# A four-layer network on one core: TensorE's attention program written out without a loop, and three orders changed in the projection stage

## Chip, cores and metric

One core of one Trainium2 chip runs the whole network in one launch. The time is the device time of one execution, in microseconds (us); three executions of the kernel before took 2825.42 to 2828.26, median 2827.91.

## What is computed

The input `x` has 64 sequences of 32 tokens (2048 rows) of 512 numbers, float32. Four layers are added to it, each of them a conditional mixing followed by a low-rank network. The change touches the fourth layer's attention:

```
q = x @ Wq.T   (32 heads of 128)      k, v = x @ Wk.T, x @ Wv.T   (8 heads of 128)
q, k = rmsnorm(q) * w, rmsnorm(k) * w ; rope at position cache_len + token
k_all = [k_cache[block_table] (512 rows), k (32 rows)] ; v_all the same
probs = softmax(q @ k_all.T / sqrt(128), rows beyond cache_len masked)
out   = (probs @ v_all) @ Wo.T
```

Each key and value head serves four query heads. Products are made in float16 with a high and a low part of each operand: three matmuls (high x high, high x low, low x high) for one product, which the helper `mm3` issues (lines 105 to 107).

## The kernel before

The program is written engine by engine: each engine has its own instruction stream, and streams meet in semaphores only (`wait_ge`, `then_inc`). There is no scheduler; the order in the text is the order on the engine. Stages follow each other: splitting of weights (`early_weights`), layers 0 to 2 (`early_layers`), the projections of layer 3 (`project`), its attention (`attention`), and the last network (`last_ffn`). Loops on the chip are written `Fori`; a Python `for` is written out.

**`project`** makes q, k and v for 16 tiles of 128 rows in 4 passes (`HP`, a pass has 8 query heads and 2 key/value heads), so 64 rounds `n`. The first two rounds are written out, the others stand in one `Fori` per pass, two rounds in its body; `rounds` does this for every engine but SyncE and TensorE, which have the same form. A round has three units `x`: keys and values (x = 0), and two units of four query heads. For each unit:
- TensorE: `unit` (12 matmuls of 512 columns, L105 to L107), then `turn` (L1093), the transposes, in float32, of an older unit, four units back: at x = 0 queries of round n-2, at x = 1 keys of round n-1, at x = 2 queries of round n-1. A `turn` waits until VectorE has taken the low part (`ev_lo`) of the one two before it, whose bank it reuses.
- ScalarE: `squares` per head (L966), at x = 0 the values' high part (L973; it waits for the store of round n-2's values), then `evac`, the high part of the transposed older unit (L982 keys, L986 queries).
- GpSimd: `power_of` (L935, L937), the reciprocal root of the norm, and `add` (L943), which sums the two halves of the rotation of the unit before.
- VectorE: at x = 0 the values' low part (L1057), `rope`, three instructions per head (L1037 to L1039), which wait for the power, and `evac`, the low part of the older unit (L1047 keys KNA, L1049 queries QTA), in that order.
- SyncE: loads the weights of a pass in six pieces of 512 KB into one of two slots (`load_w`, L889): passes 0 and 1 at the start, pass hp+1 at the start of pass hp for hp = 1 and 2. In every round it stores values (L897), keys (L902), and queries (L906). TensorE's first unit waits for all six pieces of pass 0 (L1073).

**`attention`** works through 16 tiles of 4 sequences x 8 key heads, 32 steps a tile (512 steps in all). Every engine but SyncE goes through `tiles` (L1161): tile 0 and tile 15 written out, tiles 1 to 14 in a `Fori`. A step t of TensorE (`step`, L1509) is `score` for step t+3 (3 matmuls, L105 to L107, KT), `turn` (4 transposes, L1464), `weigh` for step t-1 (12 matmuls, PT and V), at t % 8 = 0 or 4 the products with the sequence's own new keys and values, at t % 4 = 3 `turn_new` (L1470), and from step 2 on the output product of the tile before in pieces (`write_out`, WO). At step 31 of tiles 1 to 15 ScalarE also evacuates the output row of the tile before (L1313) and sends it (L1315). VectorE takes the maximum (L1355), the reciprocal (L1361) and the low part of the probabilities (L1366), ScalarE the exponential (L1288) and the high part (L1296), GpSimd normalises (L1259) and gathers the values (L1252), SyncE loads keys (L1190).

In the loop, the tile number is a register, so the values waited for are computed by instructions of TensorE's sequencer:

```
def tiles(eng, step):
    for t in range(T):
        step(0, t, True, False)
    with eng.Fori(1, NT - 1) as n:
        for t in range(T):
            step(n, t, False, False)
    for t in range(T):
        step(NT - 1, t, False, True)
```

Of the kernel before, what the change touches and what calls it, by code (L numbers as in the profile page):

```python
# [18 lines left out]
ALU = mybir.AluOpType  # L19
ACT = mybir.ActivationFunctionType  # L20
AX = mybir.AxisListType
ds = bass.ds
# [16 lines left out]
HP = HK // 2  # L39
# [92 lines left out]
def early_weights(nc, a, dram, res, w, banks, halves):  # L132
# [9 lines left out]
    with ExitStack() as ctx:  # L142
# [3 lines left out]
        def sem(name):  # L146
            return ctx.enter_context(nc.semaphore(name))
# [35 lines left out]
        bt_out, angle, trig, packed = sem("bt_out"), sem("angle"), sem("trig"), sem("packed")  # L183
# [13 lines left out]
        with nc.Block() as block:  # L197
# [72 lines left out]
            def _(dve):  # L270
# [12 lines left out]
                dve.tensor_copy(idf[:, :, :], idi[:, :, :]).then_inc(packed, 1)  # L283
                dve.wait_ge(packed, 1)
                dve.scalar_tensor_tensor(id2[:, :, :], idf[:, :, 1::2], float(PAGES), idf[:, :, 0::2], ALU.mult, ALU.add).then_inc(packed, 1)
                dve.wait_ge(packed, 2)
                dve.scalar_tensor_tensor(res["ids4"][:, :], id2[:, :, 1], float(PAGES ** 2), id2[:, :, 0], ALU.mult, ALU.add).then_inc(packed, 1)
# [541 lines left out]
def project(nc, a, dram, res, banks):  # L829
# [8 lines left out]
    with ExitStack() as ctx:  # L838
# [20 lines left out]
        names = ("const_in w_in0 w_in1 proj sq vh_hi vh_lo var_ok pw roped added turned ev_hi ev_lo "  # L859
                 "tab_ok power_ok q_out0 q_out1 k_out0 k_out1 v_out0 v_out1").split()  # L860
        s = {n: ctx.enter_context(nc.semaphore("p_" + n)) for n in names}
        w_in, q_out, k_out, v_out = ([s[n + "0"], s[n + "1"]] for n in ("w_in", "q_out", "k_out", "v_out"))
        NW = WA // CH
# [18 lines left out]
        with nc.Block() as block:  # L882
            @block.sync
            def _(sp):
                def load_w(hp):
                    if hp >= 2:
                        sp.wait_ge(s["proj"], 3 * NT * (hp - 1))
                    for i in list(range(WQ_COLS // CH, NW)) + list(range(WQ_COLS // CH)):
                        sp.dma_start(W3[:, hp % 2, :, i * CH:(i + 1) * CH],  # L889
                                     dram["w3"][hp * (W3_COLS // CH) + i, :, :].rearrange("p (h c) -> p h c", h=2)).then_inc(w_in[hp % 2], 16)  # L890
# [64 lines left out]
            def _(act):  # L955
# [46 lines left out]
                rounds(act, each, flush)  # L1002

            @block.vector
            def _(dve):
# [47 lines left out]
                def each(n, i, hp, g, first):  # L1053
                    for x, (n2, i2, x2, real) in enumerate(late_units(n, i, first)):
                        if x == 0:
# [4 lines left out]
                        if real:  # L1060
                            evac(n2, i2, x2)
# [7 lines left out]
            def _(pe):  # L1069
                def unit(n, i, x, hp, g, first):  # L1070
                    bank = banks[i * 3 + x]
                    if x == 0 and hp == 0 and first and i == 0:
                        pe.wait_ge(w_in[0], 16 * NW)  # L1073
# [34 lines left out]
                for hp in range(HP):  # L1108
                    if hp >= 1:
                        pe.wait_ge(w_in[hp % 2], 16 * NW * (hp // 2 + 1))  # L1110
# [6 lines left out]
def attention(nc, a, dram, res, banks):  # L1117
# [11 lines left out]
    with ExitStack() as ctx:  # L1129
# [50 lines left out]
        with nc.Block() as block:  # L1180
# [253 lines left out]
            def _(pe):  # L1434
# [62 lines left out]
                def write_out(n, q):  # L1497

                    if q == 0:
                        pe.wait_ge(s["o_lo"], n * (T // QU) + T // QU)  # L1500
                        if not isinstance(n, int) or n == 0:
                            pe.wait_ge(s["wo_in"], 16 * NWO)
                        pe.wait_ge(s["y_ev"], n + 1)
                    last = mm3(pe, WB[:, :], lambda h: OT[:, ds(n % 2, 1), h, q, :].rearrange("p o t -> p (o t)"),
# [25 lines left out]
                tiles(pe, step)  # L1530
# [279 lines left out]
```

## Time and profile before

| | |
|---|---|
| median of 3 executions | 2827.91 us |
| the profiled execution, and its span | 2827.06 us, 2825.3 us |
| TensorE busy | 2461.1 us (87%), 20588 matmuls |
| VectorE, ScalarE, GpSimd busy | 1937.1, 1535.4, 1351.6 us |
| stages, us from the start of the span | `project` 575 to 1245, `attention` to 2740, `last_ffn` to the end |
| mean granted TensorE clock | 0.952 of full speed |
| DMA | 510.89 MB, 181 GB/s over the span |

A line of the profile's list of groups or of the timeline names the engine, the line of the program, the operation and its operands; "PE" is TensorE, "PEld" its weight load, "DVE" VectorE, "ACT" ScalarE, "POOL" GpSimd, "SPq" and "ACTq" the issuing of transfers. In brackets stands how long the engine had been idle before the instruction, and which instruction of which engine ended that.

### The profile page before, as it was taken

Reading aid. Unit: us, or ns where it says so; the run is one execution under the profiler, and the core shown is the slowest. Engines: PE = TensorE matmul, PEld = TensorE weight load, DVE = VectorE, ACT = ScalarE, POOL = GpSimd, SP = SyncE. Lnnn points to the kernel's source line nnn. Section 1 sums busy time; section 2 is a strip of 40 time slices with the busy share of each in tenths; the row PEclk is TensorE's granted clock in tenths of the full one; section 3 lists DMA queues with packets and bytes.
Section 4 is the critical chain, followed back from the end, with each engine's and each line's share of the span. In section 5 each row is a group of like instructions: output and inputs, shape, how many; then the busy total and the mean of one; then the engine's idle time right before and its main releaser. Section 6 shows DMA issues by size and latency. Waiting matters only on the chain. (4 is left out here: it accounts for less than half of the span.)

```text
span 2825.3 us, 72073 instructions
## 1 busy us (share of the span) xinstructions
PE 2461.1 (87%) x20588; PEld 1585.6 (56%) x20588; DVE 1937.1 (69%) x5450; ACT 1535.4 (54%) x4281; POOL 1351.6 (48%) x1607
## 2 busy tenths in 40 slices
PE   0778787879899899947999999999999999999987
PEld 0443434334444444425777777777766777777754
DVE  5756665678788788846766766676666766776734
ACT  4535454445455455526666666566655666666633
POOL 5110101046666566645655555555555555655523
PEclk8889999989999999978999999999999999999998
DMA  4545354543322322258766666676666666676715
GB/s 170 193 143 199 126 206 143 193 150 83 117 78 80 118 81 78 78 185 298 237 221 225 238 211 224 224 235 216 219 220 218 217 211 219 228 239 213 243 60 195
DMA packets 371038, 510.89 MB, mean 181 GB/s; under 512 B 38115, under 2 KB 284323, under 8 KB 370084
## 3 DMA queue, kind: packets, MB, share of 16 engines
q1 hardware_dynamic: 329828, 364.98, 39.2%
q0 software_dynamic: 38720, 138.96, 14.5%
q10 hardware_dynamic: 2304, 4.20, 0.4%
q8 instruction: 150, 2.46, 0.4%
q14 instruction: 36, 0.29, 0.0%
HBM read 406.28 MB, written 101.71 MB: 180 GB/s over the span
## 5 line engine op out<-in xcount | busy, mean ns | idle before, releaser
L1259 POOL TENSOR_TENSOR SS<-SS,st 128x544 f32<-128x544 f32 x512 | 559.8, 1093 | 592.6 <-DVE st L1361 586.1
L1296 ACT ACTIVATE PT<-bank 128x512 f16<-128x512 f32 x512 | 305.1, 596 | 473.0 <-PE bank L1464 472.4
L1366 DVE SCALAR_TENSOR_TENSOR PT<-bank,PT 128x512 f16<-128x512 f32 x512 | 353.7, 691 | 123.6 <-ACT PT L1296 121.4
L1288 ACT ACTIVATE SS<-SS,st 128x544 f32<-128x544 f32 x512 | 383.6, 749 | 16.7
L1355 DVE CUSTOM_DVE_ANT_0 SS<-bank,MK,mnew 128x512 f32<-128x512 f32 x512 | 375.0, 732 | 18.5 <-PE bank L107 18.2
L105 PE MATMUL bank<-PT,V 128*128 128x128 f16 x2048 | 374.9, 221 | 0.9 <-DVE PT L1366 0.7
L106 PE MATMUL bank<-PT,V 128*128 128x128 f16 x2048 | 374.8, 221 | 0.0
L107 PE MATMUL bank<-PT,V 128*128 128x128 f16 x2048 | 374.6, 221 | 0.0
L966 ACT ACTIVATE junk<-bank 128x128 f32<-128x128 f32 x640 | 177.4, 277 | 271.3 <-PE bank L107 168.4
L1464 PEld LDWEIGHTS bank<-identf,SS 128*128 128x128 f32 x2048 | 256.3, 142 | 112.3 <-POOL SS L1259 18.1
L1464 PE MATMUL bank<-identf,SS 128*128 128x128 f32 x2048 | 313.0, 276 | 4.0 <-POOL SS L1259 3.9
L105 PE MATMUL bank<-W,x3T 128*128 128x512 f16 x768 | 293.4, 382 | 14.0 <-DMA W<-w_split 14.0
L106 PE MATMUL bank<-W,x3T 128*128 128x512 f16 x768 | 293.1, 382 | 0.0
L107 PE MATMUL bank<-W,x3T 128*128 128x512 f16 x768 | 292.7, 381 | 0.0
L1037 DVE SCALAR_TENSOR_TENSOR TT<-bank,rstd,tab 128x128 f32<-128x128 f32 x640 | 218.2, 341 | 92.6 <-PE bank L1093 85.9
L1252 POOL DMA_INDIRECT V<-v_split,ic x256 | 253.5, 990 | 41.5 <-issue 15.4
L1361 DVE RECIPROCAL st<-st 128x1 f32<-128x1 f32 x512 | 83.4, 163 | 263.4 <-PE bank L107 256.7
L105 PE MATMUL bank<-KT,QT 128*128 128x512 f16 x512 | 196.7, 384 | 64.7 <-issue 47.9
L943 POOL TENSOR_TENSOR TT<-TT,T 128x512 f32<-128x512 f32 (+1 forms) x192 | 208.8, 1087 | 55.1 <-DVE T L1039 51.9
L106 PEld LDWEIGHTS bank<-PT,V 128*128 128x128 f16 x2048 | 202.5, 99 | 6.3
L105 PEld LDWEIGHTS bank<-PT,V 128*128 128x128 f16 x2048 | 202.5, 99 | 1.9 <-issue 0.8
L107 PEld LDWEIGHTS bank<-PT,V 128*128 128x128 f16 x2048 | 202.4, 99 | 0.0
(272 smaller groups left out, 6000.8 us busy)
## 6 DMA issues: line engine op xcount, KB each, us to landing
KT<-kt_split SPq DMA_DIRECT2D x1024, 128.0 KB
bg_raw<-in_bulk SPq DMA_DIRECT2D x74, 512.0 KB, 3.8
qt_split<-QTA SPq DMA_DIRECT2D x256, 128.0 KB, 2.2
QT<-qt_split SPq DMA_DIRECT2D x64, 512.0 KB, 5.1
w_split<-bg_split SPq DMA_DIRECT2D x40, 512.0 KB, 2.9
W<-w_split SPq DMA_DIRECT2D x24, 512.0 KB, 7.6
kt_split<-bg_split SPq DMA_DIRECT2D x16, 512.0 KB, 3.1
v_split<-bg_split SPq DMA_DIRECT2D x16, 512.0 KB, 2.8
```

Of the source, the lines that this page charges most:

```text
L105: pe.matmul(psum, left(0), right(0), start=first, stop=False, skip_group_check=True)
L106: pe.matmul(psum, left(0), right(1), start=False, stop=False, skip_group_check=True)
L107: return pe.matmul(psum, left(1), right(0), start=False, stop=last, skip_group_check=True)
L943: pool.tensor_tensor(TT[:, i, x, 0:c], TT[:, i, x, 0:c], T2[:, x, 0:c], ALU.add).then_inc(s["added"], 1)
L1037: dve.scalar_tensor_tensor(t1[:, h, :], src, r, cos, ALU.mult, ALU.mult)
L1252: pool.indirect_dma_start(V[:, slot, c, :, :].rearrange("p h d -> p (h d)"), None, dram["v"], bass.IndirectOffsetOnAxis(ic[:, slot, c:c + ...
L1259: pool.tensor_tensor(SS[:, x, :], SS[:, x, :], st[:, x, 2:3].to_broadcast([P, CL + S]), ALU.mult).then_inc(s["norm"], 1)
L1288: act.activation(SS[:, x, :], SS[:, x, :], ACT.Exp, bias=st[:, x, 3:4], accum_out=st[:, x, 1:2]).then_inc(s["exp"], 1)
L1296: act.activation(PT[:, t % 2, 0, :], PTB[t % 2][:, :], ACT.Copy, scale=PSC).then_inc(s["pt_hi"], 1)
L1355: dve.tensor_tensor_reduce(cached(x), SB[t % 2][:, :], MK[:, (t // J) % 2, :], 1.0, mnew[:, (t // QU) % 2, t % QU:t % QU + 1], ALU.add, AL ...
L1366: dve.scalar_tensor_tensor(PT[:, t % 2, 1, :], PTB[t % 2][:, :], PSC, PT[:, t % 2, 0, :], ALU.mult, ALU.subtract).then_inc(s["pt_lo"], 1)
L1464: last = pe.transpose(PTB[t % 2][:, c * P:(c + 1) * P], cached(x)[:, c * P:(c + 1) * P], res["identf"][:, :])
```

## The change

TensorE's `attention` program is 512 steps in a row, without `Fori`; every wait is for a constant. The other engines keep `tiles`. In `project`, VectorE does `evac` of the older unit ahead of the values' low part and of `rope`. SyncE loads the weights of passes 0 and 1 only; ScalarE issues those of passes 2 and 3, between its loops. The key and value pieces of pass 0 get a semaphore of their own, and TensorE's first unit waits for these two pieces, its second for the four query pieces. In `early_weights` three small integer instructions count on another semaphore.

```diff
@@ early_weights
-                dve.tensor_copy(idf[:, :, :], idi[:, :, :]).then_inc(packed, 1)
-                dve.wait_ge(packed, 1)
+                dve.tensor_copy(idf[:, :, :], idi[:, :, :]).then_inc(ints, 1)
+                dve.wait_ge(ints, 9)
...
@@ project
-        def rounds(eng, each, flush):
+        def rounds(eng, each, flush, begin=None):
...
             for hp in range(HP):
+                if begin and hp >= 1:
+                    begin(hp)
                 with eng.Fori(1 if hp == 0 else 0, NT // 2) as k:
...
                 def load_w(hp):
-                    if hp >= 2:
-                        sp.wait_ge(s["proj"], 3 * NT * (hp - 1))
                     for i in list(range(WQ_COLS // CH, NW)) + list(range(WQ_COLS // CH)):
                         sp.dma_start(W3[:, hp % 2, :, i * CH:(i + 1) * CH],
-                                     ...).then_inc(w_in[hp % 2], 16)
+                                     ...).then_inc(s["wkv_in"] if hp == 0 and i >= NQW else w_in[hp % 2], 16)
...
                 for hp in range(HP):
-                    if hp >= 1 and hp + 1 < HP:
-                        load_w(hp + 1)
...
+                def begin(hp):
+
+                    if hp + 1 < HP:
+                        act.wait_ge(s["proj"], 3 * NT * hp)
+                        for i in list(range(WQ_COLS // CH, NW)) + list(range(WQ_COLS // CH)):
+                            act.dma_start(W3[:, (hp + 1) % 2, :, i * CH:(i + 1) * CH],
+                                          ...).then_inc(w_in[(hp + 1) % 2], 16)
+                rounds(act, each, flush, begin)
...
                 def each(n, i, hp, g, first):
                     for x, (n2, i2, x2, real) in enumerate(late_units(n, i, first)):
+                        if real:
+                            evac(n2, i2, x2)
                         if x == 0:
                             dve.wait_ge(s["vh_hi"], n + 1)
...
                         rope(n, i, x, g, first)
-                        if real:
-                            evac(n2, i2, x2)
...
-                    if x == 0 and hp == 0 and first and i == 0:
-                        pe.wait_ge(w_in[0], 16 * NW)
+                    if hp == 0 and first and i == 0 and x < 2:
+                        pe.wait_ge(*((s["wkv_in"], 16 * (NW - NQW)) if x == 0 else (w_in[0], 16 * NQW)))
@@ attention, TensorE
-                tiles(pe, step)
+                for n in range(NT):
+                    for t in range(T):
+                        step(n, t, n == 0, n == NT - 1)
```

The first place is TensorE's order at the border of two loop tiles. In an operand list, KT are cached keys, SS scores, PT probabilities, V values. Before, the end of the loop's body:

```order
L107 MATMUL bank<-PT,V 128x128
L1468 REGISTER_ALU
L1470 MATMUL bank<-identf,SS 128x128 x2
L1165 REGISTER_ALU
L1165 COMPARE_AND_BRANCH
```

and now, between tiles 1 and 2:

```order
L107 MATMUL bank<-PT,V 128x128
L1477 MATMUL bank<-identf,SS 128x128 x2
L105 MATMUL bank<-KT,QT 128x512
L106 MATMUL bank<-KT,QT 128x512
L107 MATMUL bank<-KT,QT 128x512
```

The branch and the register arithmetic are gone; the next tile's score product follows the transposes directly. TensorE's program has 14189 rows instead of 3809.

The second place is VectorE's order around unit x = 1 in `project`'s loop. Before, the last head of `rope`, then the older unit's keys, then unit x = 2:

```order
L1037 SCALAR_TENSOR_TENSOR TT<-bank,rstd,tab 128x128
L1038 SCALAR_TENSOR_TENSOR T<-bank,rstd,tab 128x64
L1039 SCALAR_TENSOR_TENSOR T<-bank,rstd,tab 128x64
L1045 ISA
L1047 TENSOR_TENSOR KNA<-bank,KNA 128x256
L1030 REGISTER_ALU
```

and now:

```order
L1052 ISA
L1054 TENSOR_TENSOR KNA<-bank,KNA 128x256
L1037 REGISTER_ALU
L1039 REGISTER_ALU
L1041 REGISTER_ALU
L1044 ISA
L1044 SCALAR_TENSOR_TENSOR TT<-bank,rstd,tab 128x128
```

The keys' low part moved ahead of the four heads of unit x = 1, so it no longer waits for their rotation.

The third place is ScalarE's order at the change from one pass to the next, now:

```order
L985 ACTIVATE QTA<-bank 128x4x4x32
L876 REGISTER_ALU
L876 COMPARE_AND_BRANCH
L1007 DMA W<-w_split 128x2x1024 x6
L876 UNCONDITIONAL_BRANCH
L876 ISA
```

The six loads stand between the two loops, ahead of the next pass's first squares. In SyncE's program the same six rows (L889) stood before the next pass's first store of values and are gone.

## Rows read from the trace of the kernel before

**Rows 1.** Waits of TensorE in the attention loop, 1340 to 2638 us.

```profile
PE bank L105 <- issue: 47.9, 13, 5.4
```

**Rows 2.** Timeline of TensorE at the end of tile 2 (start, duration, instruction).

```profile
1536.26 0.39 PE L1470 MATMUL bank<-identf,SS 128*128 128x128 f32 x2
1539.89 0.44 PE L105 MATMUL bank<-KT,QT 128*128 128x512 f16 x1 [3.25 <-issue]
```

**Rows 3.** Windows: tile 1, tiles 2 to 13, tile 14; busy times, PEclk, DMA share, GB/s.

```profile
1358.54:1448.61 90.07, 86.71 (x914) 64.47 (x912) 63.57 (x167) 57.70 (x149) 52.12 (x56) 1.00 0.73 244
1448.61:2549.50 1100.89, 1056.36 (x10945) 786.92 (x10945) 750.83 (x1980) 678.07 (x1740) 625.61 (x672) 0.98 0.66 222
2549.50:2637.50 88.00, 88.00 (x912) 65.94 (x913) 61.56 (x164) 54.58 (x140) 51.92 (x56) 0.98 0.66 220
```

**Rows 4.** Timeline of TensorE: the third group of transposes of tile 1 and of tile 15.

```profile
1363.74 0.44 PE L1464 MATMUL bank<-identf,SS 128*128 128x128 f32 x2
...
2643.55 0.66 PE L1464 MATMUL bank<-identf,SS 128*128 128x128 f32 x4 [0.37 <-POOL SS L1259]
```

**Rows 5.** Timeline of ScalarE: first instruction of tile 3, and of tile 15.

```profile
1538.55 0.20 ACT L1286 ACTIVATE st<-st 128x1 f32<-128x1 f32 x1 [1.00 <-ACT Yrow L1313]
...
2639.28 0.20 ACT L1286 ACTIVATE st<-st 128x1 f32<-128x1 f32 x1 [0.70 <-DVE st L1355]
```

**Rows 6.** DMA queues, 2549.5 to 2720 us: packets, MB, share of 16 engines.

```profile
q8 instruction: 15, 0.25, 0.6%
```

**Rows 7.** Waits of TensorE in the projection stage, 600 to 1245 us.

```profile
PE bank L1093 <- DVE KNA L1047: 39.6, 61, 3.3
...
PE bank L1093 <- DVE QTA L1049: 17.3, 3, 7.7
```

**Rows 8.** Timeline of TensorE in one round of the projections.

```profile
1080.20 0.38 PE L105 MATMUL bank<-W,x3T 128*128 128x512 f16 x1
...
1082.79 0.60 PE L1093 MATMUL bank<-identf,TT 128*128 128x128 f32 x4
...
1086.59 0.63 PE L1093 MATMUL bank<-identf,TT 128*128 128x128 f32 x4 [0.61 <-DVE KNA L1047]
...
1089.93 0.38 PE L105 MATMUL bank<-W,x3T 128*128 128x512 f16 x1
```

**Rows 9.** Timeline of VectorE and GpSimd in the same round.

```profile
1081.84 0.20 POOL L935 TENSOR_TENSOR var<-ssq,eps 128x4 f32<-128x4 f32 x1 [1.23 <-ACT junk L966]
...
1082.12 1.02 POOL L937 TENSOR_TENSOR rstd<-var,power 128x4 f32<-128x4 f32 x1
...
1083.45 0.35 DVE L1037 SCALAR_TENSOR_TENSOR TT<-bank,rstd,tab 128x128 f32<-128x128 f32 x1 [1.37 <-PE bank L1093]
...
1086.03 0.41 DVE L1047 TENSOR_TENSOR KNA<-bank,KNA 128x256 f16<-128x256 f32 x1
...
1086.19 1.27 POOL L943 TENSOR_TENSOR TT<-TT,T 128x512 f32<-128x512 f32 x1
...
1086.36 0.34 DVE L1037 SCALAR_TENSOR_TENSOR TT<-bank,rstd,tab 128x128 f32<-128x128 f32 x1
...
1088.93 0.68 DVE L1049 TENSOR_TENSOR QTA<-bank,QTA 128x512 f16<-128x512 f32 x1
```

**Rows 10.** Timeline of SyncE and ScalarE at the change from pass 0 to 1.

```profile
764.56 4.05 SPq L889 DMA_DIRECT2D W<-w_split  x6
768.98 0.49 SPq L897 DMA_DIRECT2D vn_split<-VHA  x1
...
776.63 0.38 ACT L973 ACTIVATE VHA<-bank 128x256 f16<-128x256 f32 x1 [10.36 <-DMA vn_split<-VHA]
```

**Rows 11.** Start of the projections: timeline of TensorE, and the weights' landing times.

```profile
587.63 0.61 PE L105 MATMUL bank<-W,x3T 128*128 128x512 f16 x1 [13.96 <-DMA W<-w_split]
...
591.97 0.38 PE L105 MATMUL bank<-W,x3T 128*128 128x512 f16 x1
...
DMA to landing us min/median/max: 4.5/8.7/11.9
```

More of the change, by code:

```diff
@@ L282, in _ @@
                 dve.tensor_scalar(res["vidx"][:, :], pgf[:, :], float(PS), pmod[:, 0:1], ALU.mult, ALU.add).then_inc(ints, 1)
-                dve.tensor_copy(idf[:, :, :], idi[:, :, :]).then_inc(packed, 1)
-                dve.wait_ge(packed, 1)
-                dve.scalar_tensor_tensor(id2[:, :, :], idf[:, :, 1::2], float(PAGES), idf[:, :, 0::2], ALU.mult, ALU.add).then_inc(packed, 1)
-                dve.wait_ge(packed, 2)
-                dve.scalar_tensor_tensor(res["ids4"][:, :], id2[:, :, 1], float(PAGES ** 2), id2[:, :, 0], ALU.mult, ALU.add).then_inc(packed, 1)
+                dve.tensor_copy(idf[:, :, :], idi[:, :, :]).then_inc(ints, 1)
+                dve.wait_ge(ints, 9)
+                dve.scalar_tensor_tensor(id2[:, :, :], idf[:, :, 1::2], float(PAGES), idf[:, :, 0::2], ALU.mult, ALU.add).then_inc(ints, 1)
+                dve.wait_ge(ints, 10)
+                dve.scalar_tensor_tensor(res["ids4"][:, :], id2[:, :, 1], float(PAGES ** 2), id2[:, :, 0], ALU.mult, ALU.add).then_inc(ints, 1)
                 for c in range(KC):
@@ L857, in project @@
         VH = sb("VHA", [P, 2, 2, 2, HD], F16)
-        names = ("const_in w_in0 w_in1 proj sq vh_hi vh_lo var_ok pw roped added turned ev_hi ev_lo "
+        names = ("const_in w_in0 w_in1 wkv_in proj sq vh_hi vh_lo var_ok pw roped added turned ev_hi ev_lo "
                  "tab_ok power_ok q_out0 q_out1 k_out0 k_out1 v_out0 v_out1").split()
@@ L862, in project @@
         w_in, q_out, k_out, v_out = ([s[n + "0"], s[n + "1"]] for n in ("w_in", "q_out", "k_out", "v_out"))
+        NQW = WQ_COLS // CH
         NW = WA // CH
@@ L885, in load_w @@
                 def load_w(hp):
-                    if hp >= 2:
-                        sp.wait_ge(s["proj"], 3 * NT * (hp - 1))
                     for i in list(range(WQ_COLS // CH, NW)) + list(range(WQ_COLS // CH)):
                         sp.dma_start(W3[:, hp % 2, :, i * CH:(i + 1) * CH],
-                                     dram["w3"][hp * (W3_COLS // CH) + i, :, :].rearrange("p (h c) -> p h c", h=2)).then_inc(w_in[hp % 2], 16)
+                                     dram["w3"][hp * (W3_COLS // CH) + i, :, :].rearrange("p (h c) -> p h c", h=2)).then_inc(s["wkv_in"] if hp == 0 and i >= NQW else w_in[hp % 2], 16)
                 def store(n, i, hp, g):
@@ L1001, in flush @@
                         evac(n2, i2, x2, (n2 - i2) // 2)
-                rounds(act, each, flush)
+                def begin(hp):
[3 more added lines that the diff above has]
+                            act.dma_start(W3[:, (hp + 1) % 2, :, i * CH:(i + 1) * CH],
+                                          dram["w3"][(hp + 1) * (W3_COLS // CH) + i, :, :].rearrange("p (h c) -> p h c", h=2)).then_inc(w_in[(hp + 1) % 2], 16)
+                rounds(act, each, flush, begin)
             @block.vector
@@ L1109, in _ @@
                     if hp >= 1:
-                        pe.wait_ge(w_in[hp % 2], 16 * NW * (hp // 2 + 1))
+                        pe.wait_ge(w_in[hp % 2], 16 * NW * (hp // 2 + 1) - (0 if hp % 2 else 16 * (NW - NQW)))
                     with pe.Fori(1 if hp == 0 else 0, NT // 2) as k:
@@ L1500, in write_out @@
                         pe.wait_ge(s["o_lo"], n * (T // QU) + T // QU)
-                        if not isinstance(n, int) or n == 0:
+                        if n == 0:
                             pe.wait_ge(s["wo_in"], 16 * NWO)
                         pe.wait_ge(s["y_ev"], n + 1)
-                    last = mm3(pe, WB[:, :], lambda h: OT[:, ds(n % 2, 1), h, q, :].rearrange("p o t -> p (o t)"),
+                    last = mm3(pe, WB[:, :], lambda h: OT[:, n % 2, h, q, :],
                                lambda h: WO[:, h, q, :], q == 0, q == HQ - 1)
```

2 lines of the change are left out of this document (1 added, 1 removed).

## The prediction

> **What bounds the kernel now.** The kernel is a row of stages on one core, and in the two long ones, the projections (from 575 to about 1245 us) and the attention (to about 2740), TensorE is the engine that is nearly always busy. So I looked only for the stretches in which TensorE stands still, and for what ends each.
>
> First the waits of TensorE inside the attention loop. One line holds nearly everything: 13 waits, 47.9 us, released by "issue", that is by nothing that the profile can name [rows 1]. The timeline shows where one of them lies [rows 2]: the two transposes that end the loop's body start at 1536.26, and the first score product of the next tile starts at 1539.89, 3.25 us after TensorE fell idle. The loop runs 14 times, so it jumps back 13 times: one wait for each jump. The standstill has a second price: the granted clock of these tiles is 0.98 and not 1.00 [rows 3], so TensorE falls to the lower of its two clock levels (1.2 instead of 2.4 GHz) for a short time around each jump, and works slowly then. Three windows give both costs. Tile 1, entered without a jump, has 86.71 us of TensorE work at a granted clock of 1.00. The twelve tiles that follow take 1100.89 us, 91.74 each, with 88.03 of work each. So a jump costs 3.71 us of standstill and 88.03 - 86.71 = 1.32 us of slow work. Tile 14, entered by a jump but left by falling through, is 88.00 long with 88.00 busy: no gap at its end.
>
> Then the waits of the projection stage [rows 7]: TensorE waits 61 times, 39.6 us, for VectorE's subtraction of the keys (KNA), and 3 times, 17.3 us, for that of the queries (QTA), the longest 7.7. One round of 64 in detail [rows 8]: TensorE starts the first product of the key unit's successor at 1080.20, works 2.59 us per unit of 12 products, and is stopped once, at 1086.59, for 0.61 us. VectorE's side of the same round [rows 9]: it begins to rotate four heads at 1083.45, after idling 1.37, and only at 1086.03 does it subtract the keys, for which TensorE is waiting. The subtraction had been possible since ScalarE's copy, long before; it stood behind the rotation in VectorE's program.
>
> **The change, part by part.** All sums are made against the profiled execution, 2827.06 us with a span of 2825.3; the median of the three times is 0.85 us above it.
>
> *TensorE's attention program without a loop.* The 13 jumps go, and with them 13 x 3.71 = 48.2 us of standstill and 13 x 1.32 = 17.2 us of slow work [rows 3]. What comes instead is read from the one tile border behind which all is as it will be: from tile 14 to 15, where TensorE has no jump but ScalarE has the output row of a tile to evacuate and to send. There the third group of transposes starts 2643.55 - 2637.50 = 6.05 us after the border, with a wait of 0.37 for GpSimd's normalisation [rows 4]. Behind the border of tile 1, where no output row is evacuated, it starts 1363.74 - 1358.54 = 5.20 after it. So about 0.85 us of each border comes back as a wait behind ScalarE: 13 x 0.85 = 11.0. The other engines keep their loops and their own jumps. ScalarE's jump shows as at most 1.00 us of idle time, against 0.70 at the border where it has none [rows 5], so 0.3 us per border, 4 us in all, is the bound for it; I don't book it but keep it in the range, because part of it hides. The instructions must still be fetched. In a stretch of 170.5 us across the border without a jump, 15 fetches are seen in TensorE's instruction queue, one per 11 us [rows 6], and the tile windows around have no idle time; the loop fetches its body anew on every turn too, so the number of fetches hardly grows. I cost them at nothing. Term: 48.2 + 17.2 - 11.0 = **54 us** (ends: 42, if other engines' jumps and a little clock loss come out; 65, if nothing comes back).
>
> The Trainium skill, page "Runtime: NRT & Kernel Launch", section "Instruction fetch mechanics", says that a taken jump out of the small fetched window forces a fetch before execution goes on, while straight code is prefetched; the trace agrees (3.25 us at the jump [rows 2], none at the fall-through).
>
> *VectorE subtracts before it rotates.* TensorE's round now is 9.73 us (1080.20 to 1089.93 [rows 8]). Without a stop it would be three units of 2.59, and ten float32 transposes at 0.11 (0.60 for four, where one takes 0.27): 7.77 + 1.10 = 8.87. VectorE needs per round: two rotations of four heads at 2.58 (1083.45 to 1086.03), one of two heads at half, 1.29, two query subtractions at 0.59, and the key subtraction and the values' at 0.33 each (durations less the 0.08 by which the next instruction overlaps): 8.3 us [rows 9], still under 8.87. The new order makes VectorE wait for ScalarE's copy before a rotation, but a rotation must wait anyway for GpSimd's power: the idle 1.37 before 1083.45 is the room into which the 0.59 or 0.33 of a subtraction moves. The tightest ring then runs through GpSimd: rotation of four heads and hand-over 2.74 (1083.45 to 1086.19), GpSimd's addition 1.27, its two small operations and hand-over 1.61 (1081.84 to 1083.45), the next rotation 2.58, subtraction 0.59: 8.8 us per round [rows 9], hardly under TensorE's 8.87. I take a new round of 8.9 and, since the mean old round (9.73 and 9.80 alternate) is 9.76, a gain of 0.86, over the 60 rounds that have the stop: **51.6 us**. Ends: only the visible idle, 60 x 0.61 = 36; and 60 x 0.93 = 56.
>
> *Weights of passes 2 and 3 by ScalarE.* At a change of pass SyncE issues six loads of 512 KB (764.56, 4.05 us) and then the store of the values, at 768.98; ScalarE, which must not overwrite the values before, waits 10.36 us, until 776.63 [rows 10]. TensorE stands 7.5 and 7.7 us at the two changes (with the 2.07 at the stage's end these are the 17.3 of [rows 7]), and, as behind a jump, some 1.3 us of slow work follow each: 17.8. With the loads on ScalarE's queue the store is issued 4 us sooner and no longer stands behind 3 MB. But ScalarE now spends about 4 us on issuing, in the place of its idle time, and its squares, hence GpSimd's powers and the rotations, start some 3 us late. VectorE's subtractions are due two units (5.9 us) after the transposes, so most of that is absorbed. I keep 3 us for both changes together: **15 us** (ends: 8, 18). The Trainium skill, page "Trainium Kernel Development and Optimization", section "Key Constraints", says that issuing from several engines only saves the sequencer's issue time. By it, only the 4.05 us at each change would be won, 8 instead of 15. No row of before decides between the two; the lower end stands for that case.
>
> *Key and value weights first.* TensorE starts at 587.63, after 13.96 us, when all six pieces are in; its second unit starts at 591.97 [rows 11]. With the split semaphore the first unit needs two pieces only and runs while the other four land (a piece takes 4.5 to 11.9 us). The second unit then starts at about 587.7 instead of 591.97: at most 4.3, and I take **3.5**, since part of it will run at the lower clock; ends 2 and 5. The other loads that SyncE issues here stay.
>
> *The integer steps' semaphore* in the first stage only changes its name: same instructions, same waits, nothing. The register arithmetic that the unrolled program drops ran beside matmuls: there is no TensorE idle in a loop tile but at its border [rows 3], so nothing.
>
> Sum: 54 + 51.6 + 15 + 3.5 = 124. 2827 - 124 = **2703 us**. What would be late next is TensorE itself, in both stages.
>
> **The rivals.**
>
> *A: the rounds don't get shorter.* VectorE has 8.3 us of work per round and the ring through GpSimd 8.8; were waits to add 0.9 us to either, the stop would only move to another instruction. For it: the two numbers are close to 8.87. Against: the ring's parts were each read at their length, and TensorE tolerates a subtraction two units late. Time: 2827 - 73 = 2754. Chance 0.08.
>
> *B: the jump isn't the cause of the 47.9 us.* "issue" names nothing. If the gap were another wait at a tile's border (a register, an address), it would stay: 2827 - 70 = 2757. Against: the borders 0 to 1 and 14 to 15 have all the same waits and no such gap [rows 3, 4]. Chance 0.04.
>
> *C, the other side: straight code starves TensorE.* 14 tiles x 8 fetches are 112 fetches in straight code that before belonged to a loop. If the latency of a fetch showed each time, as it does at a jump (3.7 us), that would be 112 x 3.7 = 414 us, less the 124: 3117 us. It decides from 124 / 112 = 1.1 us per fetch. For it: the DMA engines are busy 0.66 of the time here. Against: the 15 fetches of [rows 6] passed with no idle time before them. Chance 0.03.
>
> **How the numbers follow.** My forecast has 0.85, rivals A, B, C 0.08, 0.04, 0.03. The low ends add up to 42 + 36 + 8 + 2 = 88 (2739 us), the high ends to 65 + 56 + 18 + 5 = 144 (2683). With 3 to 6 us more on either side, for the offset to the median and for what the parts do to each other, the range is 2680 to 2745; it holds the forecast's spread and leaves out the rivals, 0.15, and little else. A measurement of this kernel tells 0.2%, 5.6 us, from no change. A and B are faster too; C is slower, and I add a little for what I haven't thought of: faster 0.95, within 0.2% 0.01, slower 0.04.
>
> **What the new profile would show.** Step one is right if TensorE has no "issue" waits in the attention and tiles 2 to 14 take 87.5 us each, with a granted clock of 1.00; wrong if 13 gaps remain or many small ones appear, 11 us apart. Step two: no wait for KNA in the rounds, and 8.9 us per round; if VectorE is busy throughout and TensorE waits for "added" or "roped" values instead, A holds. Step three: the value stores land in about 2 us at the changes of pass, and TensorE's gap there is under 2 us. Step four: the first product at about 581, then a pause until 587.7. The prediction is wrong if the stage times don't move by 54 and 70 us.

## The result, and the profile after

The changed kernel takes 2698.42 us (median of 3, 2698.06 to 2699.57) against 2827.91: ratio 0.9544, 95% interval 0.9528 to 0.9561, or 129.5 us less. The forecast was 2703. The profiled execution took 2698.06 us with a span of 2696.3; the mean granted clock rose from 0.952 to 0.964. In the series of the first four experiments below, one execution of the kernel before (5206.41 us) and one of the kernel with only the attention written out (4328.26 us) were far longer than the others: the ratios leave them out, and the medians given would be 0.7 and 1.2 us lower without them.

Where the time came from, by the starts of TensorE's instructions in both traces (the projections up to the last eight transposes, which end the stage in both):

| stretch | before | after | less | forecast |
|---|---|---|---|---|
| projections: first matmul to the last eight transposes | 649.20 (587.63 to 1236.83) | 576.62 (584.43 to 1161.05) | 72.6 | |
| first projection matmul starts | 587.63 | 584.43 | 3.2 | |
| these two together | | | 75.8 | 70.1 |
| tiles 1 to 14 | 1278.96 | 1228.64 | 50.3 | 54 |
| everything else (tiles 0 and 15, early stages, last network) | | | 2.9 | 0 |

The spans differ by 129.0 us. First the windows of TensorE in the attention after the change: tile 1, tiles 2 to 13, tile 14; length, busy time, PEclk, DMA share, GB/s, as in [rows 3].

```profile
1283.78:1370.32 86.54, 86.54 (x914) 1.00 0.73 241
1370.32:2424.55 1054.23, 1041.56 (x10946) 1.00 0.70 231
2424.55:2512.42 87.87, 86.80 (x914) 1.00 0.72 229
```

The granted clock is 1.00 in all three: the slow work is gone, since 12 tiles now have 1041.56 / 12 = 86.80 us of work each, where tile 1 had 86.71 before. But the twelve tiles have 1054.23 - 1041.56 = 12.67 us of standstill, 1.06 per border. The waits of TensorE over tiles 1 to 14, 13 borders (total, times, longest), say what it is:

```profile
PE bank L1471 <- POOL SS L1266: 7.3, 13, 0.6
PE bank L105 <- DVE PT L1373: 6.4, 13, 0.6
```

No "issue" wait is left of the 13 in [rows 1]. In their place each border has two small waits, for VectorE's low part of the probabilities and for GpSimd's normalisation. The timeline behind the border from tile 13 to 14 (at 2424.55) shows where they begin, with ScalarE:

```profile
2425.03 0.59 ACT L1320 ACTIVATE Yrow<-bank 128x512 f32<-128x512 f32 x1
2425.80 0.37 ACTq L1322 DMA_DIRECT2D y_rows<-Yrow  x1
2426.61 0.20 ACT L1293 ACTIVATE st<-st 128x1 f32<-128x1 f32 x1 [0.98 <-ACT Yrow L1320]
...
2429.03 0.22 PE L105 MATMUL bank<-PT,V 128*128 128x128 f16 x1 [0.51 <-DVE PT L1373]
...
2431.07 0.44 PE L1471 MATMUL bank<-identf,SS 128*128 128x128 f32 x2 [0.56 <-POOL SS L1266]
```

ScalarE takes 0.59 us for the output row of the tile before and then is idle for 0.98 before the small instruction that begins the next exponential; in that time it issues the row's transfer and, still in a loop, jumps. In the second and third step of the tile that reaches TensorE.

Now the projections. The only wait of TensorE from 600 to 1150 us, where [rows 7] had 61 for KNA and two of 7.5 and 7.7 for QTA:

```profile
PE bank L1100 <- DVE QTA L1056: 0.2, 1, 0.2
```

And one round (timeline of TensorE and VectorE), to be laid beside [rows 8, 9]; it is cut one unit later in the order, at the first product of a key unit:

```profile
781.29 0.38 PE L105 MATMUL bank<-W,x3T 128*128 128x512 f16 x1
...
781.54 0.41 DVE L1054 TENSOR_TENSOR KNA<-bank,KNA 128x256 f16<-128x256 f32 x1
...
782.33 0.35 DVE L1044 SCALAR_TENSOR_TENSOR TT<-bank,rstd,tab 128x128 f32<-128x128 f32 x1 [0.37 <-POOL rstd L936]
...
783.88 0.60 PE L1100 MATMUL bank<-identf,TT 128*128 128x128 f32 x4
...
784.90 0.68 DVE L1056 TENSOR_TENSOR QTA<-bank,QTA 128x512 f16<-128x512 f32 x1
...
790.16 0.38 PE L105 MATMUL bank<-W,x3T 128*128 128x512 f16 x1
```

The round is 790.16 - 781.29 = 8.87 us. The keys are subtracted at 781.54, ahead of the rotation at 782.33, and the transposes that need this bank run at 783.88 without a wait. VectorE still waits 0.37 for GpSimd's power where it idled 1.37 before: the subtraction took the place of idle time.

The start of the stage and a change of pass (from 0 to 1, timeline of TensorE, then of ScalarE's and SyncE's issuing):

```profile
584.43 0.61 PE L105 MATMUL bank<-W,x3T 128*128 128x512 f16 x1 [8.85 <-DMA W<-w_split]
...
589.83 0.39 PE L105 MATMUL bank<-W,x3T 128*128 128x512 f16 x1 [0.46 <-DMA W<-w_split]
```

```profile
728.88 0.68 ACTq L1007 DMA_DIRECT2D W<-w_split  x1
...
729.02 0.39 SPq L898 DMA_DIRECT2D vn_split<-VHA  x1
...
729.59 3.65 ACTq L1007 DMA_DIRECT2D W<-w_split  x5
...
743.37 0.38 ACT L972 ACTIVATE VHA<-bank 128x256 f16<-128x256 f32 x1 [3.17 <-DMA vn_split<-VHA]
```

The second unit starts at 589.83 instead of 591.97 [rows 11], although the stage itself began later: SyncE issued the first weight load at 577.39 instead of 575.47. From that issue to the second unit it is 12.44 us instead of 16.50. At the changes of pass the longest waits of ScalarE for a value store are 3.17 and 3.32 us instead of 10.36 [rows 10] and 10.54, and TensorE hardly feels them: the two changes, which cost 8.2 and 9.6 us beyond an even round before, now cost 0.6 each.

### The profile page after: what moved, and what is told of

The parts are those of the page before. It is cut to its first block and busy times, and to the rows that moved or that the text cites. A ratio compares the mean times of both kernels' runs of the same rounds, so it can differ in the third digit from the quotient of the medians.

```text
span 2696.3 us, 70434 instructions
## 1 busy us (share of the span) xinstructions
PE 2416.3 (90%) x20588; PEld 1575.9 (58%) x20588; DVE 1933.6 (72%) x5450; ACT 1529.1 (57%) x4281; POOL 1350.3 (50%) x1607
## 3 DMA queue, kind: packets, MB, share of 16 engines
q0 software_dynamic: 38720, 138.96, 15.6%
## 5 line engine op out<-in xcount | busy, mean ns | idle before, releaser
L105 PE MATMUL bank<-PT,V 128*128 128x128 f16 x2048 | 370.0, 219 | 7.3 <-DVE PT L1373 7.2
L106 PE MATMUL bank<-PT,V 128*128 128x128 f16 x2048 | 370.0, 219 | 0.0
L107 PE MATMUL bank<-PT,V 128*128 128x128 f16 x2048 | 370.0, 219 | 0.0
L1471 PE MATMUL bank<-identf,SS 128*128 128x128 f32 x2048 | 309.3, 274 | 11.4 <-POOL SS L1266 11.2
L105 PE MATMUL bank<-KT,QT 128*128 128x512 f16 x512 | 195.1, 381 | 16.3 <-DMA KT<-kt_split 16.2
```

Source lines behind the costliest of these rows:

```text
L105: pe.matmul(psum, left(0), right(0), start=first, stop=False, skip_group_check=True)
L106: pe.matmul(psum, left(0), right(1), start=False, stop=False, skip_group_check=True)
L107: return pe.matmul(psum, left(1), right(0), start=False, stop=last, skip_group_check=True)
L1471: last = pe.transpose(PTB[t % 2][:, c * P:(c + 1) * P], cached(x)[:, c * P:(c + 1) * P], res["identf"][:, :])
```

## The experiments

All ratios are against the kernel before, run on the same chip in the same series, with 95% intervals.

### The three parts alone

Each starts from the kernel before. **Only the attention program:**

```diff
-                tiles(pe, step)
+                for n in range(NT):
+                    for t in range(T):
+                        step(n, t, n == 0, n == NT - 1)
```

> The kernel before with TensorE's attention program written out, nothing else. Theory (a jump costs 3.71 us of standstill and 1.32 of slow work, 1.13 comes back at each border): 13 x (91.74 - 87.84) = 51 us less, 2777 us, tiles of 87.8 us. Rival (the parts of the change need each other, or the 'issue' gaps stay): over 2800.

Measured: 2780.94 us, 0.9830 (0.9809 to 0.9851), 48.7 less than the 2829.64 beside it. The same twelve tiles:

```profile
1450.95:2505.22 1054.27, 1041.56 (x10946) 1.00 0.70 231
```

Per tile this is the changed kernel's length to a hundredth, so the attention's gain owes nothing to the other parts.

**Only VectorE's order:**

```diff
                     for x, (n2, i2, x2, real) in enumerate(late_units(n, i, first)):
+                        if real:
+                            evac(n2, i2, x2)
                         if x == 0:
...
                         rope(n, i, x, g, first)
-                        if real:
-                            evac(n2, i2, x2)
```

> The kernel before with VectorE's low parts ahead of the rotation, nothing else. Theory: 60 rounds get shorter from 9.76 to 8.86 us, 54 us less, 2774 us; the gaps of 7.5 us at the changes of pass stay, since the weights still stand ahead of the value store. Rival (the new order alone also frees the changes of pass, since stores are issued earlier): 2760 or less. Rival (ScalarE's weight loads carry the gain): 2820.

Measured: 2769.74 us, 0.9793 (0.9767 to 0.9820), 59.9 less. Rounds take 8.86 us, no wait for KNA is left, and the two gaps at the changes of pass stay. The waits from 720 to 1050 us:

```profile
ACT VHA L973 <- DMA vn_split<-VHA: 19.7, 3, 9.7
...
PE bank L1093 <- DVE QTA L1049: 12.9, 2, 6.6
```

**Only the weights:** ScalarE issues those of passes 2 and 3, and TensorE's first unit waits for two pieces (the diff's parts `begin`, `load_w` and `wkv_in`).

> The kernel before with ScalarE's weight loads and the split semaphore at the start, old VectorE order, TensorE's loop kept. Theory: the two gaps at the changes of pass (17.8 us with their slow work) nearly go, and the start wins 2 us: 18 us less, 2810 us. Rival (only the issue time of 4.05 us per change is won): 10 us less, 2818. Rival (in the old order ScalarE's delay shows in full, 3 us per change): 2816.

Measured: 2813.20 us, 0.9948 (0.9928 to 0.9968), 16.4 less. The waits for KNA stay (63 of them from 600 to 1245 us), and at the changes of pass only gaps of 1.65, 0.97 and 0.93 us are left. The three parts add up to 48.7 + 59.9 + 16.4 = 125.0 us, against 129.5 for all: the interval of each is about 6 to 7 us to either side, so the sum agrees within the noise, which fits their lying in three kinds of places.

### How many jumps

The loop's body is two tiles, so there are 6 jumps instead of 13 (from the kernel before):

```diff
-                tiles(pe, step)
+                for t in range(T):
+                    step(0, t, True, False)
+                with pe.Fori(0, (NT - 2) // 2) as j:
+                    for i in range(2):
+                        for t in range(T):
+                            step(j * 2 + (i + 1), t, False, False)
+                for t in range(T):
+                    step(NT - 1, t, False, True)
```

> The kernel before with a TensorE loop whose body is two tiles, run 7 times: 6 jumps instead of 13. Theory (the cost belongs to the jump, whatever the body's length): 7 x 3.9 = 27 us less, 2801 us, and 6 gaps of about 3.7 us. Rival (the gap is a wait at each tile's border): no change. Rival (the gap grows with the body that is fetched again): 6 gaps of about 7 us.

Measured: 2813.32 us, 0.9953 (0.9935 to 0.9971), 16.3 less. TensorE's waits in the attention, and the window of one pair of tiles:

```profile
PE bank L105 <- issue: 28.0, 6, 5.0
...
PE bank L1464 <- POOL SS L1259: 6.9, 16, 0.6
PE bank L105 <- DVE PT L1366: 3.7, 8, 0.6
```

```profile
1814.33:1995.53 181.20, 175.18 (x1827) 0.99 0.69 226
```

Six jumps, six "issue" waits: the gap belongs to the jump and to nothing else at a tile's border. Borders without a jump show the pair of small waits, 1.05 us. The gain fell short of the expected 27 because a jump now costs 28.0 / 6 = 4.67 us of standstill (4.3 to 5.0) and not 3.7 (3.0 to 5.4 before). That is 6 us of the missing 11, and the borders at 1.05 instead of 0.85 are another 1.4; the rest is within the interval. Why a jump over a body twice as long costs 1 us more is not shown by any run: the cost does not stay the same, and does not double either.

### The changes of pass: what the weights' place costs

Two kernels, each the changed one with the weights of passes 2 and 3 issued by SyncE again. In the first the loads stand ahead of the pass's first value store, in the second right behind it:

```diff
+                    if hp >= 1 and hp + 1 < HP:
+                        sp.wait_ge(s["proj"], 3 * NT * hp)
+                        load_w(hp + 1)
```

```diff
+                    early = hp >= 1 and hp + 1 < HP
+                    if early:
+                        for i in range(2):
+                            store(hp * NT + i, i, hp, i)
+                            if i == 0:
+                                sp.wait_ge(s["proj"], 3 * NT * hp)
+                                load_w(hp + 1)
+                            store_turned(hp * NT + i, i, hp, i)
```

> The changed kernel, but SyncE issues the weights of passes 2 and 3 again, at the start of a pass. The comparison is with the kernel before. Theory (a value store behind 3 MB on the same queue lands late): gaps of 6 to 8 us at both changes, 15 us more than the changed kernel's 2698: 2713. Rival (with VectorE's new order the stores are early enough): 2700.

> The changed kernel, but SyncE issues the weights of passes 2 and 3, right behind the first value store of the pass instead of ahead of it. Theory (what costs is a value store that stands behind 3 MB on its queue, not SyncE's issue time): ScalarE's wait of some 10 us for that store goes, the next round's store waits some 3 us as in the changed kernel, and TensorE's gaps are under 2 us: 2700 us. Rival (the 4 us that SyncE spends on issuing are what costs, since the key and query stores now wait for them): gaps of 4 us, 2708. Rival (the second round's store stands behind the 3 MB in its turn): 2712, no better than with the loads ahead.

Measured: 2718.54 us, 0.9617 (0.9599 to 0.9635), and 2702.16 us, 0.9562 (0.9547 to 0.9576). The timeline of SyncE's issuing at the first change, loads ahead:

```profile
748.27 3.95 SPq L890 DMA_DIRECT2D W<-w_split  x6
752.59 0.40 SPq L898 DMA_DIRECT2D vn_split<-VHA  x1
```

and loads behind:

```profile
750.76 0.45 SPq L898 DMA_DIRECT2D vn_split<-VHA  x1
751.26 3.92 SPq L890 DMA_DIRECT2D W<-w_split  x6
755.23 0.72 SPq L903 DMA_DIRECT2D kn_split<-KNA  x1
```

The issuing takes SyncE 3.95 us in one and 3.92 in the other. What differs is which transfer follows which, and with it two things: with the loads ahead the store is issued 3.95 us later, and it lands later after its issue. These are the landing times of the two stores above, loads ahead, then behind, and last that of the next round's store with the loads behind (issued at 759.73):

```profile
DMA to landing us min/median/max: 8.0/8.0/8.0
```

```profile
DMA to landing us min/median/max: 1.9/1.9/1.9
```

```profile
DMA to landing us min/median/max: 5.4/5.4/5.4
```

Waits from 720 to 1050 us, loads ahead:

```profile
ACT VHA L975 <- DMA vn_split<-VHA: 20.2, 4, 9.7
...
PE bank L1096 <- DVE QTA L1052: 12.9, 2, 6.6
```

With the loads behind, TensorE has no such wait, and ScalarE's is:

```profile
ACT VHA L980 <- DMA vn_split<-VHA: 12.1, 16, 2.9
```

The 2.9 us are the wait for the next round's store, which does stand behind the six loads; when it is issued, at 759.73, three of the six have landed, the last one lands at 762.92. From the stage's first matmul to its last eight transposes it is 592.4 us (586.28 to 1178.71) with the loads ahead, 576.2 (588.34 to 1164.57) with the loads behind, and 576.6 in the changed kernel. So the order costs 16 us, 8 per change, and whether ScalarE or SyncE issues is worth nothing that the stage shows. Between the two last kernels the medians differ by 3.7 us with overlapping intervals, and in the profiled executions the stage starts 3.9 us later in the one with SyncE.

The Trainium skill, page "Trainium Kernel Development and Optimization", section "Key Constraints", says that issuing from several engines saves only the sequencer's issue time. The measurement differs: moving the loads from SyncE (loads ahead) to ScalarE's queue shortened the stage by 592.4 - 576.6 = 15.8 us, where the issue time was 2 x 3.95 = 7.9. The part beyond it is the queue, since a store behind the loads landed 8.0 us after its issue and one ahead of them 1.9. ScalarE's queue is a way to get the store out from behind 3 MB, one of two.

### The borders of the attention tiles

Three kernels, each the changed one plus one edit. **ScalarE's program is written out as well** (f2), **all of ScalarE's, VectorE's and GpSimd's** (f3), or **the output row is evacuated before the probabilities of step 31** and sent where it was before (f4):

```diff
@@ f2 (f3: the same for the three engines)
-                tiles(act, step)
+                for n in range(NT):
+                    for t in range(T):
+                        step(n, t, n == 0, n == NT - 1)
@@ f4
                         exps(n, t + 2)
+                    if t == T - 1 and not first:
+                        y_evac(n - 1)
                     probs_hi(n, t)
...
-                        y_evac(n - 1)
+                        y_send(n - 1)
```

> The changed kernel with ScalarE's attention program written out too. Theory (0.28 us of the 1.13 us of waits behind each border is ScalarE's own jump): tiles 2 to 14 of 87.56 instead of 87.84 us, 3.7 us less than 2698: 2695. Rival (the 0.28 comes from VectorE's or GpSimd's jump): 2698.

> The changed kernel with the attention programs of ScalarE, VectorE and GpSimd written out too. Theory: as with ScalarE alone, 2695. Rival (straight code for all makes fetches miss): slower than 2698.

> The changed kernel, with ScalarE evacuating a tile's output row ahead of the probabilities of step 31, where it idles 0.84 us, and sending it where it did. Theory (what comes back at a border is ScalarE's 0.59 us evacuation and its hand-over to the send, ahead of the next tile's exponential): the first exponential starts 0.8 us earlier, tiles of 87.1 us, 14 x 0.8 = 11 us less than 2698: 2687. Rival (the waits come from something else at the border, the new keys' scores for instance): 2698.

Measured, in one series: 2695.19 us, 0.9535 (0.9517 to 0.9553); 2692.00 us, 0.9528 (0.9510 to 0.9547); 2690.12 us, 0.9523 (0.9505 to 0.9542). These intervals overlap each other and that of the changed kernel, so the tile is the better measure (the length that most of tiles 2 to 13 have). It is 87.84 us in the changed kernel, 87.30 with ScalarE straight, 87.11 with all straight, 87.03 with the early row. TensorE's waits from 1380 to 2500 us are down to one line in each, here for ScalarE straight:

```profile
PE bank L1473 <- POOL SS L1266: 6.8, 12, 0.6
```

So ScalarE's own jump cost 0.54 us per border: the wait for PT is gone, that for GpSimd stays. ScalarE's idle time behind the output row fell from 0.98 to 0.40:

```profile
1548.09 0.20 ACT L1293 ACTIVATE st<-st 128x1 f32<-128x1 f32 x1 [0.40 <-ACT Yrow L1320]
```

The jumps of VectorE and GpSimd together cost 0.19. These prices hold with the output row where it was, and do not simply add: the early row alone, with all three jumps kept, wins 0.81.

**All of it together** (g2), and the row is sent in step 4 of the next tile:

```diff
+                    if t == T - 1 and not first:
+                        y_evac(n - 1)
...
+                    if t == 4 and n >= 2:
+                        y_send(n - 2)
```

> The changed kernel, the attention programs of ScalarE, VectorE and GpSimd written out, the output row evacuated ahead of the probabilities of step 31 and sent in step 4 of the next tile. Theory (all that comes back at a border is what ScalarE does ahead of the next exponential): tiles of 86.7 us, as without an output row, 14 x 1.13 = 16 us less than 2698: 2682. Rival (the last 0.4 us belongs to GpSimd's or VectorE's place in the border's order): tiles of 87.0, 2687.

Measured: 2678.56 us, 0.9487 (0.9473 to 0.9502). Twelve tiles in one window:

```profile
1367.00:2404.29 1037.29, 1037.22 (x10946) 1.00 0.72 235
```

In 1037.29 us TensorE stands still for 0.07. Eleven of the tiles are 86.42 us and one 86.71: these twelve tiles are now TensorE's work and nothing else.

### The attention's start

GpSimd gathers the second sequence's values in steps 2 to 5, and the pieces of WO are loaded four at a time behind each sequence's loads (from the changed kernel):

```diff
-                for b in range(2):
-                    rows_of(b, b, True)
-                    for c in range(CC):
-                        gather(b, c)
+                rows_of(0, 0, True)
+                for c in range(CC):
+                    gather(0, c)
...
-                    if 2 <= j < 2 + CC and not (first and b == 0) and not (last and b == BT - 1):
+                    if 2 <= j < 2 + CC and not (last and b == BT - 1):
...
-                for i in range(NWO):
...
+                    for i in range(b * (NWO // BT), (b + 1) * (NWO // BT)):
+                        load_wo(i)
```

> The changed kernel with another start of the attention: the 16 pieces of the output weights are issued four at a time behind each sequence's loads of tile 0 instead of all at once ahead of sequence 2, and the second sequence's values are gathered in steps 2 to 5. Theory (the 13.0 us wait for VN is a small load behind 8 MB on SyncE's queue, the 16.2 us wait for KT shares the DMA engines with the second gather): the VN wait goes with some of the slow work behind it, the KT wait shrinks by up to 4 us: 15 to 20 us less than 2698, 2681. Rival (the loads of sequence 2 are late anyway): the wait moves to KT at step 16, 2695.

Measured: 2692.09 us, 0.9530 (0.9515 to 0.9544). TensorE's waits from 1160 to 1365 us, in the changed kernel:

```profile
PE bank L105 <- DMA KT<-kt_split: 16.2, 1, 16.2
PE bank L105 <- DMA QT<-qt_split: 13.8, 1, 13.8
PE bank L105 <- DMA VN<-vn_split: 13.0, 1, 13.0
```

and here:

```profile
PE bank L105 <- DMA QT<-qt_split: 13.2, 1, 13.2
PE bank L105 <- DMA KT<-kt_split: 11.7, 1, 11.7
...
PE bank L105 <- DMA V<-v_split,ic: 3.8, 4, 1.8
PE bank L105 <- DMA VN<-vn_split: 3.0, 3, 1.8
PE bank L105 <- issue: 1.7, 1, 1.7
```

14.5 us of waits for KT and VN go, and 5.5 come back as waits for V and "issue". Tile 0 takes 79.00 us instead of 86.67, and tile 1 88.48 instead of 86.54. From the last transpose of the projections (1162.57 and 1163.57) to the end of tile 1 it is 197.0 us instead of 207.8, 10.7 less, where 17 were forecast; which transfers the new waits stand for is not shown. The time does not settle even this gain: its interval overlaps that of the changed kernel (0.9528 to 0.9561), and in the profiled execution the last network, which no edit touched, took 3.6 us more.

**The borders and the start together:**

> The changes of g2_borders and g3_start together on the changed kernel. Theory: they lie in different places and add up, 2698 - 16 - 17 = 2665. Rival (one eats the other's slack): over 2675.

Measured in 5 rounds: 2674.77 us, 0.9464 (0.9451 to 0.9477). This is the fastest version found, 23.7 us below the changed kernel by the medians (23 by the ratios). Against the borders alone the median is 3.8 us lower, with intervals that touch (0.9451 to 0.9477, 0.9473 to 0.9502). By the traces, the stretch from the last transpose of the projections to the end of tile 1 is 206.3 us with the borders alone and 198.6 with both: 7.7 of the start's 10.7 us stay.

## Why the prediction was right, and where it was off

**The cause of the gap: right.** "13 waits, 47.9 us, released by issue" was put down to the jump. Writing out TensorE's program alone removed all 13, and with six jumps there were six. Rival B, that the gap is something else at a border, is out: it would have kept 13. What about a jump takes the time, the fetch of the code or the branch itself, no run separates. But not every jump costs it: TensorE's loop in the projections has a body of two rounds, 92 products and transposes against some 912 in a tile, and jumps back 27 times without one "issue" wait, before and after.

**The slow work behind a jump: right.** 88.03 us of work per tile became 86.80 at a granted clock of 1.00, 1.23 less against the 1.32 expected.

**What comes back at a border: sized too small.** The step said that "about 0.85 us of each border comes back as a wait behind ScalarE", from the one border where no engine jumps, and kept the 0.3 us of the other engines' jumps unbooked. Measured, the standstill is 1.06 us per border (12.67 / 12) and the tile is 87.84 instead of 87.5. Two sizes were off, in opposite directions, and it is partly luck that the sum came near. What the step booked per tile, 86.71 + 0.85 = 87.56 without any jump, is 87.11 in f3, where no engine jumps: the output row brings back 87.11 - 86.42 = 0.69 against g2, in which it no longer stands there. What it left unbooked, the other engines' jumps, is 0.54 + 0.19 = 0.73 and not at most 0.3. That bound was taken from ScalarE's idle time at two borders [rows 5], but the 0.70 at the border without a jump was ended by VectorE's maximum, not by ScalarE's own order; behind the output row without a jump f2 shows 0.40. So the term was 50.3 and not 54.

**The rounds: right, a little undersized.** The new round is 8.86 us (8.9 forecast), which makes 60 x (9.76 - 8.86) = 54 instead of 51.6. The visible stop of 0.61 understated what a stop costs: by the starts, the transposes at 1086.59 come 0.99 us behind the last product (1085.60), where 0.21 is usual, and waits under 0.15 us, which the view doesn't list, add about 0.1 per round. The ring through GpSimd, reckoned at 8.8, did not show: rival A, with rounds no shorter, is out, since TensorE has no wait in them. One part of the ring was misread. The idle 1.37 before 1083.45 was said to end with GpSimd's power, but [rows 9] put its end down to TensorE's transposes (L1093); the power was there at 1082.12 + 1.02 = 1083.14. With 1.30 instead of 1.61 the ring is 8.5 us, and VectorE's idle time of 0.37 ahead of the rotation fits it.

**The changes of pass: the mechanism was right, the price too low.** 17.8 us were at stake, 15 booked, and 17.8 - 1.3 = 16.5 won (0.62 and 0.64 are left). Of the 3 us held back for ScalarE's issuing little was needed: with SyncE issuing behind the store (g1) the changes cost 0.2 and 0.1 us, with ScalarE issuing 0.6 each. The sign named for this step, value stores landing in about 2 us, came only in part: the pass's first store landed in 2.3 us, the next round's in 4.1 (4.4 at the second change), with no cost to TensorE. The step weighed 15 against 8 for the issue time alone. The stage with the loads ahead is 15.8 us longer than the changed kernel's, and the store's landing time of 8.0 against 1.9 us shows why it is more than the issuing.

**Key and value weights first: right, a little undersized.** By the clock of the whole kernel only 591.97 - 589.83 = 2.14 us were won against 3.5 booked, and the first product came at 584.43 and not at 581. But the first load was issued 577.39 - 575.47 = 1.92 us later, a shift that the kernels show with no edit there (e1, e2 and e4, with the old start, issue it at 580.48, 577.63 and 581.58). From that issue to the second unit it is 16.50 - 12.44 = 4.06 us less; in the four kernels with one semaphore the stretch is 15.6 to 18.3 us, in the ten with two 11.2 to 12.5. The first unit runs at 0.61 to 0.64 us per matmul for its first ten (0.38 in the second unit), so it ends at about 589.4, and the other pieces came 0.46 us after that.

**Instruction fetches at nothing: right.** The profile of the changed kernel has this line of DMA queues, for the whole span:

```profile
q8 instruction: 128, 2.10, 0.3%
```

Before, it was 150 packets and 2.46 MB, and with six jumps (e4) 143. In tiles 2 to 13 alone it was 108 packets with the loop and is 88 now. That this queue is TensorE's is seen from f3: with the other three engines' programs written out it stays at 128, while the other instruction queue, q14, goes from 36 to 82. So the straight program is fetched no more than the loop was, since the loop fetched its body on every turn, and in the twelve tiles of g2, with 88 fetches, TensorE stood still for 0.07 us. Rival C is out.

**The rest.** The terms that were measured, 50.3 + 54 + 16.5 + 4.1, less the 1.9 by which the stage began later, make 123; the spans differ by 129.0. Of the other 6, 3.9 are the last network: from the last output product to the end it took 77.7 us before and 73.8 after. No edit touches it, and over the fourteen profiles it lies between 73.8 and 78.2 us, for kernels with and without the change. So these 3.9 us are luck as far as the runs show. The remaining 2 are small differences: the rounds and the end of the projections 3 less, tile 0 1.4 more.

## What to carry to other kernels

A recurring "issue" gap at the same place, whose count is that of a loop's jumps, was the price of the loop here. Test it by changing the number of jumps, write that engine's program out, and first look whether the body was refetched on every turn anyway; a loop with a short body may cost nothing. Price what comes back from the border where the other engines also stand as they will, and let each engine's jump count, since behind a 3.7 us gap the 0.5 us of the next engine hide. A small store behind large loads in one queue landed about when they did, so put such a store first or give it another queue; and of two orders on an engine, do first what a full engine waits for, if the other work must wait for something else anyway.

## What the runs showed of the hardware

- A jump of TensorE over a one-tile body cost 3.7 us of standstill (13 jumps, 3.0 to 5.4), over a two-tile body 4.67 (6 jumps, 4.3 to 5.0, e4), with 1.2 to 1.3 us of work at the lower clock level behind it (88.03 against 86.80 and 86.71 per tile), 1.6 in e4 (175.18 against 2 x 86.80). Over a body of two projection rounds it showed no "issue" wait (27 jumps). A jump of ScalarE cost its successor 0.54 us (f2), those of VectorE and GpSimd 0.19 together (f3).
- Straight code was fetched at 16 KB per packet, one in about 12 us (88 in the 1054 us of tiles 2 to 13), with the DMA engines busy 0.70 of the time, and TensorE never waited for it there.
- A store of 128 KB issued behind six loads of 512 KB in one queue landed 8.0 us after its issue (f1; 7.6 in the kernel before), one ahead of them 1.9 (g1). ScalarE waited 9.7 us for the first. With the loads on ScalarE's queue the stores beside them took 2.3 to 4.4 us to land. On which engine the loads were issued made no difference that the stage shows (576.2 and 576.6 us).
